# GpSimd's threshold search no longer waits for the end of the recurrence

**Profile.** The page is one execution under the profiler, slowest core; times in us unless marked ns, Lnnn a source line. Parts: engine busy times, 40 slices in busy tenths (PEclk is TensorE's granted clock), DMA queues, the critical chain, the costliest instruction groups (busy, mean ns, idle before and its releaser), DMA issues.

```text
span 1797.3 us, 25837 instructions
## 1 busy us (share of the span) xinstructions
PE 1578.2 (88%) x8927; PEld 810.0 (45%) x8927; DVE 1127.0 (63%) x2330; ACT 772.4 (43%) x1007; POOL 753.4 (42%) x955
## 2 busy tenths in 40 slices
PE   5885999689999899999799879989879889898689
PEld 2333666333333344343366547776634333333256
DVE  6778333798788787884233333334378978787941
ACT  2321333615565555656433334444344334344443
POOL 0003636454554536363645454600004546667800
PEclk9997899859999999999799989997979889899879
DMA  5000000323001010000000000000062000000000
GB/s 149 0 1 1 1 1 0 116 55 54 2 16 41 2 45 12 2 2 2 1 1 1 0 0 1 0 0 1 0 183 56 23 23 2 1 0 2 0 7 18
DMA packets 39124, 36.90 MB, mean 21 GB/s; under 512 B 10190, under 2 KB 36271, under 8 KB 38898
## 3 DMA queue, kind: packets, MB, share of 16 engines
q1 hardware_dynamic: 36826, 28.48, 5.6%
q10 hardware_dynamic: 2136, 7.10, 2.0%
q0 software_dynamic: 64, 0.00, 0.0%
HBM read 26.10 MB, written 8.91 MB: 19 GB/s over the span
## 4 chain that ended last, share of the span: by engine, by line
PE 70%; DVE 14%; issue 3%; ACT 3%; POOL 2%; DMA 1%; SPq 0%; DVEq 0%; POOLq 0%; ACTq 0%
PE PS L1427 11%; PE PS L1001 10%; PE PS L1375 10%; PE PS L1446 10%; PE PS L989 10%; PE PS L1875 3%; PE PS L1893 3%; DVE sb_rope_mp L1611 3%; POOL sb_H L1533 2%; DVE sb_latent_mp L1611 2%; DVE sb_latent_rec L1641 1%; PE PS L1887 1%; PE PS L994 1%; PE PS L1085 1%; PE PS L1404 1%
## 5 line engine op out<-in xcount | busy, mean ns | idle before, releaser
L1611 DVE TENSOR_REDUCE sb_rope_mp<-PS 128x1 f32<-128x512 f32 (+3 forms) x560 | 344.5, 668 | 67.7 <-PE PS L1379 33.3
L1488 ACT ACTIVATE sb_rope_PT<-PS 128x1024 f32<-128x1024 f32 (+3 forms) x320 | 273.3, 895 | 212.3 <-PE PS L1431 114.2
L1053 DVE SCALAR_TENSOR_TENSOR sb_X<-PS,sb_gates,sb_X 128x128 f32 (+1 forms) x320 | 90.2, 344 | 238.4 <-PE PS L1001 238.2
L1375 PE MATMUL PS<-sb_rope_K,sb_rope_Q 96*128 96x512 bf16 (+3 forms) x640 | 212.8, 372 | 7.6 <-ACT sb_rope_V L1473 6.5
L1611 DVE TENSOR_REDUCE sb_latent_mp<-PS 128x1 f32<-128x512 f32 (+2 forms) x280 | 175.6, 668 | 36.7 <-PE PS L1375 26.9
L593 POOL TENSOR_SCALAR sb_pbelow<-sb_pa,sb_ptrial 128x512 f32<-128x512 f32 x124 | 194.0, 1575 | 6.4
L600 POOL TENSOR_TENSOR sb_pbelow<-sb_pbelow 128x1024 f32<-128x1024 f32 (+1 forms) x248 | 182.4, 735 | 19.6
L989 PE MATMUL PS<-sb_HT,sb_w 128*128 (+1 forms) x384 | 181.9, 611 | 3.6 <-DVE sb_seed L528 1.9
L1427 PE MATMUL PS<-sb_rope_Q,sb_rope_K 99*128 99x512 bf16 (+3 forms) x640 | 181.1, 354 | 1.4 <-ACT sb_rope_PT L1488 0.9
L1427 PE MATMUL PS<-sb_latent_Q,sb_latent_K 96*128 96x512 bf16 (+7 forms) x640 | 158.8, 369 | 5.3 <-ACT sb_w0b L1488 2.4
L1030 ACT ACTIVATE sb_moe_hidden<-PS,sb_vec 128x512 f32<-128x512 f32 x128 | 87.5, 687 | 158.7 <-PE PS L989 154.6
(11 more groups left out here) (322 smaller groups left out, 2622.3 us busy)
## 6 DMA issues: line engine op xcount, KB each, us to landing
sb_latent_Q<-latent_parts SPq DMA_DIRECT2D x48, 128.0 KB, 2.8
sb_rope_Q<-rope_parts ACTq DMA_DIRECT2D x9, 384.0 KB
rope_parts<-sb_rope_parts SPq DMA_DIRECT2D x24, 128.0 KB, 2.4
latent_parts<-sb_latent_parts SPq DMA_DIRECT2D x12, 256.0 KB, 2.7
sb_rope_tab<-in_rotation SPq DMA_DIRECT2D x1, 2048.0 KB, 8.2
sb_rope_K<-rope_parts ACTq DMA_DIRECT2D x6, 256.0 KB
latent_parts<-sb_latent_parts SPq DMA_DIRECT2D x12, 128.0 KB, 2.4
sb_latent_K<-latent_parts SPq DMA_DIRECT2D x48, 32.0 KB, 2.2
```

Source lines behind the costliest of these rows:

```text
L1053: ins = v.scalar_tensor_tensor(xi, k.PS[:, 4 + b:5 + b, i * P:(i + 1) * P], gate, xi, ALU.mult, ALU.add)
L1375: ins = pe.matmul(k.PS[:, bank, at:at + w], self.Q[0:self.rows, g % 2, j, 0, q0:q0 + P], self.K[0:self.rows, g % 2, j % self.kheads, 0, kc ...
L1488: s.activation(self.PT[u % self.B][:, 2 * p:2 * p + 2, q0:CH], k.PS[:, 2 * p:2 * p + 2, q0:CH], ACT.Exp, scale=self.scale).then_inc(self.e ...
L1611: v.tensor_reduce(self.mp[:, n % 2, kc, heads[0]:heads[-1] + 1, i], k.PS[:, bank, 0:len(heads) * w].rearrange("p (h k) -> p h k", h=len(he ...
```

**Starting point.**

| | before |
|---|---|
| median of 3 runs | 1803.63 us (1799.49 to 1818.74) |
| profiled execution | 1799.15 us, span 1797.3 us |
| TensorE busy | 1578.2 us (88%) |
| VectorE busy | 1127.0 us (63%) |
| ScalarE busy | 772.4 us (43%) |
| GpSimd busy | 753.4 us (42%) |
| mean granted TensorE clock | 0.92 |
| chain that ended last | PE 70%, DVE 14%, issue 3%, ACT 3%, POOL 2% |

**Reference program.**

```python
def step(s, rkvw):                                   # block 1, over 2048 positions, 16 heads of 8
    r_t, k_t, v_t, w_t = rkvw
    bonus = jnp.exp(u + k_t)[..., :, None] * v_t[..., None, :]
    o_t = jnp.einsum('bhi,bhij->bhj', r_t, s + bonus)
    s = jnp.exp(w_t)[..., None] * s + k_t[..., :, None] * v_t[..., None, :]
    return (s, o_t)
...
def _perturb_attractive(w, scale=0.8, sparsity=0.1):  # of W1, b1, W2, b2 in blocks 6 and 8
    a = jnp.abs(w)
    flat = a.ravel()
    n = flat.shape[0]
    k = max(1, int(n * sparsity / 2))
    s = jnp.sort(flat)
    thr_bot = s[k - 1]
    thr_top = s[n - k]
    tier = jnp.where(a >= thr_top, -1.0, jnp.where(a <= thr_bot, 1.0, 0.0))
    return w + scale * w * tier
...
x = x + rwkv(layernorm(x));  x = x + moe(layernorm(x));       x = x + rope_attention(layernorm(x))
x = x + moe(layernorm(x));   x = x + full_attention(layernorm(x))
x = x + ffn(layernorm(x));   x = x + latent_attention(layernorm(x));  x = x + ffn(layernorm(x))
```

**Change tried.** The search's wait for the recurrence is taken out. It waits only for the setup's copies and for the loads. No instruction's operands change.

```diff
@@ class Perturb, __init__ @@
         sb = k.sb
-        self.after = []
         self.steps = k.sem("perturb_steps")
@@ class Perturb, gpsimd @@
         ch = Chain(g, self.steps)
-        for sem, val in self.after:
-            g.wait_ge(sem, val)
         g.wait_ge(k.setup.ready, 1)
         g.wait_ge(k.setup.loaded_rest, k.setup.n_rest)
@@ build, rwkv @@
                 rw.alloc(arena)
-            perturb.after = [(rw.ready, NC)]
             stages.extend([SetupCopies(k), rw, LaterWeights(k)])
```

**Effect.** New time over old: 1.0082, so slower.

| | before | after |
|---|---|---|
| median of 19 runs each | 1799.49 us (1793.79 to 1818.74) | 1816.17 us (1810.09 to 1824.7) |
| ratio | | 1.0082, 95% interval 1.0064 to 1.0100 |
| span of the profiled execution | 1797.3 us | 1808.7 us |

A forecast was written before the change was run, and what follows sets the result against it. The prediction held that the kernel does not wait for GpSimd where the change acts, and that VectorE drives the recurrence. Nothing saved, and 16 us of collisions halved to 8 us of loss, gave 1811 us, range 1800 to 1824.

The forecast's parts named there:

- the sign: Whole kernel: forecast slower, at 1811 us; chance 0.03 of faster by over 1%, 0.75 within 1%, 0.22 slower by over 1%.
- the search was off the path: GpSimd's search: it already had about 45 us to spare before VectorE reads its last row, so starting earlier saves nothing.
- company would stretch VectorE's two-tile instructions in the recurrence: Recurrence: the search's setting up and some 3.7 rounds beside it lengthen VectorE's work by 16 us, 8 on the path.
- 14 collisions of 1.14 us: Recurrence: three collisions per search round and three in the setting up, priced from a rope-stage addition taking 1.83 for 0.69 us.
- The halving: Recurrence: half of the 16 us taken off, since VectorE idles 5.58 us at a chunk's end for TensorE; 8 us left.
- nothing else would change: Stages behind the recurrence: the search lies beside them either way, and the last 128 us, freed of it, give nothing back.
- the search would only be shifted, to end near 1042 us: GpSimd's search: begun at about 34 us, it would end near 1042 us and have 170 us to spare.
- the way to 1828 us: Recurrence: scans and state multiplications stretched in every busy stretch of GpSimd, some 30 us of VectorE, making the kernel clearly slower.

**Why the forecast of the sign and the range held, and where its sum was wrong.**

**What the outcome was.** The kernel was forecast at 1811 us, in a range of 1800 to 1824, and became 0.8% slower (1816.17 us for 1799.49). Taking the wait away saved nothing, and the work that it had held back now met VectorE in two places: in the recurrence (4 to 6 us) and at the layer norm ahead of the full attention (7 us). In the profiled execution another 2.9 us went at the head of the recurrence, before the search began; why is open.

**That the search was off the path: right.** Before, the search's last transfer was issued at 1169.6 us and its row first read at 1215.8. After, the transfer is issued at 1064.7, and the end of the program gained nothing from it.

**That company would stretch VectorE's two-tile instructions in the recurrence: right in kind, too large in size.** The prediction put 14 collisions of 1.14 us on it, 16 us, and took half off for slack, which left 8. The 32 scans took 45.4 us for 40.9 and the 32 products of r and the state 24.8 for 21.7, so 7.6 us in all. VectorE's wait for TensorE inside the chunks fell from 4.3 to 0.3 us, and 4.1 us reached the end of the recurrence. With the setting up and four rounds run beside the recurrence, and the search's own 31 rounds still behind it, the recurrence was 6.3 us longer and the kernel's ratio 1.0029 (0.9991 to 1.0066). The halving was fair, and so was the number of collisions: 13 scans and state products were clearly stretched. Their price was about twice too high, 0.6 us on average for the 1.14 us taken from the rope attention: scans near the start of the recurrence took 1.50, 1.62 and 1.63 us for 1.28, and only one 2.98 us.

**That nothing else would change, since later stages have the search beside them either way: wrong.** This is the step that failed. For the later stages it treated the search as even company, and did not ask what its last 24 us would fall on. The search is not even: in each round of some 30 us GpSimd shows no busy time for about 13 us around the sum over partitions, while the last pass is large SBUF instructions without a gap. Begun earlier, it moved from 1131 us, beside full attention where VectorE waits for TensorE, to 1026 us, onto the norm that starts at 1035 us. There TensorE and ScalarE wait for VectorE. The 16 normalizations took 8.10 us for 4.19, and TensorE, which had waited longer and with more gaps, then did two groups of projections in 3.78 us for 1.98. From this norm to the next the kernel took 188.4 us for 181.4. Two runs show this cause from both sides, by the lengths of norm and stage more than by the time of the whole kernel. With the last pass held back behind the norm in the changed kernel, the norm took 4.18 us, the stage 182.4 us, and the ratio was 1.0030 (0.9985 to 1.0075). With the wait for the recurrence left in, the search cut to 27 rounds and its last pass placed on the norm, the norm took 9.39 us, the stage 188.0 us, and the ratio was 1.0050 (1.0004 to 1.0097), though the medians of all runs are only 2.8 us apart (1808.29 for 1805.51).

The page "TensorE: Matmul & The Clock Gate" of the Trainium skill, in its Part 1, has the array's clock throttled to half after idling until activity releases it. The granted clock of 1030 to 1050 us agrees: 0.59 after, with 9.1 us of matmul in it, for 0.85 before with 14.4. Before, it was 0.50 (1.2 GHz) from 1031 to 1036 us, behind a wait of 5.5 us, and 1.00 (2.4 GHz) for the projections; after, still 0.50 from 1045 to 1050 us, in the projections.

**That the search would only be shifted, to end near 1042 us: wrong, and it bears on the step that failed.** The forecast shifted the whole search by 127.6 us, but its last transfer was issued at 1064.7 us. Beside the recurrence its rounds took 35 to 36.5 us for 30 to 31, and from its start to the last pass it took 993.6 us for 969.5. GpSimd grew by 23.0 us of busy time, VectorE by 12.0: the company cost the engine off the path more. An estimate from these figures: a search of unchanged length, begun at 32.6 us, would have started its last pass at 1002 us and ended the dense part at 1026, ahead of the norm at 1035. So it seems to be GpSimd's own slowing, harmless by itself, that put the pass onto the norm. No run tried it.

**How the parts add up.** In the two profiled executions the recurrence took 7.0 us more (4.1 us of company, 2.9 us of slow projections at its head), the stage from the full attention's norm to the next 7.05 us, and all others together 2.6 us less, which makes the 11.4 us. In times of the whole kernel the recurrence's company alone gives 0.0029 and the pass on the norm alone 0.0050, together 0.0079, for 0.0082 measured. The intervals are some 0.004 to each side, and the medians of all runs give only 0.0005 and 0.0015, so this sum proves nothing. That 1811 us came near was in part luck. It was 8 us on 1803.63 us, the median of three runs; on the 1799.49 us of 19 runs it would have been 1807. Of the 14.8 us measured the forecast had about half: the growth of VectorE's work was put too large, and the norm was left out.

**That scans and state products would be stretched in every busy stretch of GpSimd, the way to 1828 us: did not happen.** With GpSimd only writing (memsets beside the recurrence, busy for 74 of 126 us), scans stayed at 1276 ns and the ratio at 1.0009 (0.9967 to 1.0051). In its setting up and its comparisons, where GpSimd reads SBUF, they were stretched too, but by 0.2 to 0.4 us each, and in all by 7.6 us and not 30. By these runs it counts that GpSimd reads SBUF while VectorE reads two tiles there.

**What stays open.** The first projections of the recurrence ran at half speed in the profiled execution after and cost it 2.9 us. That was at 20.9 us, and the search begins at 32.6, so the search's company did not do it. In the run with the last pass held back they were slow too (2.04 and 1.71 us for 1.10 and 1.02, about 1.5 us lost), in the kernel before and in the three kernels that keep the wait ahead of the 31 rounds (one with the last pass placed on the norm, one with four extra rounds and one with memsets beside the recurrence) they were not. Whether it belongs to the change or to these two executions is not shown; the granted clock of 20 to 28 us reads 1.00 in both kernels. The rope attention, with the same instructions, took between 552.2 and 561.8 us from norm to norm in the six profiled executions, which is why single spans do not show losses of this size, and timed runs and stage lengths had to. How much of this is the phase of the search's rounds against that stage was not tried.

**What to carry to other kernels.**

Work that is off the critical path still has a place where it costs least. Before moving it, list what each dense stretch of it will lie beside afterwards, up to its very end, and look first for short stages in which every engine waits for one: here a norm of 4 us lost 7 us in its stage, a recurrence of 140 us lost 4 to 6. Ask too whether the moved work will keep its length beside its new company: here it took 24 us longer and landed elsewhere than the shift alone would have put it. If background work must start early, a wait that keeps its dense part behind such a stage gives back some of the loss (188.4 to 182.4 us in that stage here).

**What the runs showed of the hardware.**

Sixteen normalizations of 128x128 from SBUF to SBUF, each with one tile and two per-partition scalars, take 4.19 us alone and 8.10, 8.55 and 9.39 us beside dense GpSimd reading and writing, about twice as long. A single scan beside the search's halving additions grew as much (2.98 us for 1.28). Whether it is GpSimd's reading or its writing that stretches the norm was not separated. The section "Who interferes with whom" of "SBUF — State Buffer" in the Trainium skill counts VectorE's `tensor_scalar` among the operations that can take the port pair shared with GpSimd; the three stretched norms agree.

The collision is two-sided. GpSimd's busy time rose from 753.4 to 776.4 us with the same 955 instructions, its rounds beside the recurrence from some 30 to 35 and 36 us, and a single scan to 2.98 us, while memsets of the same engine left the mean of the 32 scans at 1276 ns.
